# Attention of 1,024 queries over 6,404 keys: 27 of 400 four-head exponential steps on VectorE, over eight passes

## What was changed

Scores of 27 of the 400 steps (one key tile, four heads, one query half) no longer go into the tiles that ScalarE takes. TensorE writes each of their 108 chunks alone into the value bank that the running pass doesn't use. VectorE splits off an exponent by an addition of a large constant and multiplies a polynomial by it (`split_exponent`, `pair_until`), and TensorE later takes the value products of these steps from VectorE's buffer, with a scaled copy of V. What is left is 1,500 chunks in 500 tiles. There are now eight passes (a group of heads and one query half each), four for the first half of the queries and then four for the second; each pass loads the key segments anew, by one transfer a segment whose source rows are repeated. V stands once in SBUF, nine columns a head (eight and a one). The queries are stored and loaded in another order and all four groups stay resident. After the fourth pass the output projection, the residual, the layer norm and the first layer of the main branch for the first half of the queries run between the tiles of the later passes. The layer norm's square root before the feed-forward layers and the gate's exponential become powers on GpSimd. The last bias is added to the residual once, in place of eight products with a row of ones, and the output leaves in three pieces.

```diff
+QSCALE = SCALE / (4.0 * math.log(2.0))
+ESCALE = 4.0 * math.log(2.0)
...
+MAGIC = 1.5 * 2.0 ** 21 + 0.25 * 383
+C5 = 1.3595107320097566
+R0 = 0.7929909
+A1, B1 = 0.17040694762516811, 1.272584845263978
+A2, B2 = -1.1993498695574036, 0.7288907538224542
...
+PASSES = [(g, half) for half in range(NHALF) for g in range(NG)]
+NP = len(PASSES)
...
+D_PLAN = [
+    (0, 49, (22, 26, 30, 33), 46),
+    (0, 48, (37, 41, 44, 48), 61),
+    (1, 34, (52, 56, 60, 69), 81),
...
+DKT = [[kt for p, kt, _, _ in D_PLAN if p == q] for q in range(NP)]
+STEPS = [(p, kt) for p in range(NP) for kt in range(FULL + 1) if kt not in DKT[p]]
+CHUNKS = [(n, j) for n, (_, kt) in enumerate(STEPS) for j in (range(GH) if kt < FULL else [None])]
+NT = len(CHUNKS) // CPT
+assert len(CHUNKS) % CPT == 0
...
+def pv_bank(p):
+    return p % 2
...
+            rows = k_dram[GH * PASSES[p][0]:GH * (PASSES[p][0] + 1), :, :, a:b].rearrange("j a d n -> (j a d) n")
+            sp.dma_start(region_k[:, a:b], rows.unsqueeze(1).broadcast_to([P // PARTS, PARTS, b - a])).then_inc(kst_in[s], 16)
...
+                for p in range(1, NP):
                     for s in range(NSEG):
-                        chunks = (s + 1) * SEG_T * NHALF * GH if s < NSEG - 1 else CH_G
-                        sp.wait_ge(scores_ready, (g - 1) * TL_G + (chunks - 1) // CPT + 1)
-                        load_k(sp, g, s)
-                    if g + 1 < NG:
-                        load_q(sp, g + 1)
+                        sp.wait_ge(scores_ready, tile_of_segment(p - 1, s) + 1)
+                        if spare_of_segment(p - 1, s):
+                            sp.wait_ge(spare_psum, spare_of_segment(p - 1, s))
+                        load_k(sp, p, s)
...
+                for t in range(NT):
                     act.wait_ge(scores_ready, t + 1)
                     if t >= NPR:
-                        g, i = divmod(t - NPR, TL_G)
-                        act.wait_ge(pv_done, g * QD_G + CHUNKS[g][CPT * i + CPT - 1][3] + 1)
-                    act.activation(probs[:, t % NPR, :], ps[slot_of_tile(t) % NSB][:, :], ACT.Exp, scale=SCALE).then_inc(exp_ready, 1)
+                        act.wait_ge(pv_done, values_through(t - NPR))
+                    act.activation(probs[:, t % NPR, :], ps[t % NSB][:, :], ACT.Exp, scale=ESCALE).then_inc(exp_ready, 1)
...
+            act.wait_ge(pre_taken, CB)
+            act.activation(hid[0][:, :, 0:BANK], pre[:, :, :], ACT.Gelu_apprx_tanh).then_inc(main0_ready, 1)
...
+            def first_half_main(link):
+                take_first_attT()
+                residual(0, po[EPI_BANK][:, :], link)
+                dve.wait_ge(std_ready, 2)
+                scale_rows(halves[0])
+                dve.wait_ge(xnT_psum, NHALF + 1)
+                v.tensor_copy(xnT[:, 0:BANK], po[EPI_BANK][:, :]).then_inc(xnT_ready, 1)
+                dve.wait_ge(xnT_ready, NHALF + 1)
+                link(v.tensor_reduce(msum[:, 0:1], xnT[:, 0:BANK], AX.X, ALU.add))
+                for cb in range(CB):
+                    dve.wait_ge(pre_psum, cb + 1)
+                    v.tensor_scalar(pre[:, cb, :], po[EPI_BANK][:, :], b1T[:, E * CB + cb:E * CB + cb + 1], None,
+                                    ALU.add).then_inc(pre_taken, 1)
...
+                def split_exponent(c, n):
+                    i, m = divmod(c, 2)
+                    part = slice(m * BANK, (m + 1) * BANK)
+                    src = po[1 - pv_bank(pass_at(SPARE[n][0]))][:, :]
+                    dve.wait_ge(spare_psum, n + 1)
+                    d_count(("u", c), v.tensor_scalar(du[:, i % 2, part], src, MAGIC, None, ALU.add))
+                    pair_until(i - 1, 1 + 3 * m)
+                    dve.wait_ge(d_step, d_mark["u", c])
+                    v.scalar_tensor_tensor(df[:, i % 2, part], du[:, i % 2, part], MAGIC, src,
+                                           ALU.subtract, ALU.subtract).then_inc(spare_taken, 1)
+                    pair_until(i - 1, 3 + 3 * m)
+                def pair_until(i, stage):
+                    if i < 0:
+                        return
+                    u, f, q = du[:, i % 2, :], df[:, i % 2, :], dq[:, :]
+                    d, half = divmod(i, 2)
+                    res = dres[:, d % 2, half * 2 * BANK:(half + 1) * 2 * BANK]
+                    while d_stage[i] < stage:
+                        d_stage[i] += 1
+                        if d_stage[i] == 1:
+                            dve.wait_ge(d_step, d_mark["u", 2 * i + 1])
+                            dve.wait_ge(spare_taken, SPARE_OF["score", 2 * i + 1] + 1)
+                            d_count(("e", i), v.tensor_scalar(u.bitcast(U32), u.bitcast(U32), 23, None, ALU.logical_shift_left))
+                        elif d_stage[i] == 2:
+                            if d >= 2:
+                                dve.wait_ge(pv_done, VALUES_OF_D[d - 2] + 1)
+                            if half == 0:
+                                p, kt, _, _ = D_PLAN[d]
+                                heads = slice(GH * PASSES[p][0], GH * (PASSES[p][0] + 1))
+                                v.tensor_scalar(vd[:, d % 2, :].rearrange("p (h m) -> p h m", m=V9), v9[:, kt, heads, :],
+                                                C5, None, ALU.mult)
+                            d_count(("q1", i), v.scalar_tensor_tensor(res, f, A1, f, ALU.add, ALU.mult))
+                        elif d_stage[i] == 3:
+                            d_count(("q2", i), v.scalar_tensor_tensor(q, f, A2, f, ALU.add, ALU.mult))
+                        elif d_stage[i] == 4:
+                            dve.wait_ge(d_step, max(d_mark["q1", i], d_mark["e", i]))
+                            d_count(("p1", i), v.scalar_tensor_tensor(res, res, B1, u, ALU.add, ALU.mult))
+                        elif d_stage[i] == 5:
+                            dve.wait_ge(d_step, max(d_mark["p1", i], d_mark["q2", i]))
+                            d_count(("p2", i), v.scalar_tensor_tensor(res, q, B2, res, ALU.add, ALU.mult))
+                        else:
+                            dve.wait_ge(d_step, d_mark["p2", i])
+                            v.scalar_tensor_tensor(res, f, R0, res, ALU.subtract, ALU.mult).then_inc(d_ready, 1)
...
+                def score_tile(t):
+                    if t >= NSB:
+                        pe.wait_ge(exp_ready, t - NSB + 1)
+                    for m in range(CPT):
+                        n, j = CHUNKS[CPT * t + m]
+                        last = scores(ps[t % NSB][:, m * BANK:(m + 1) * BANK], *STEPS[n], j)
+                    last.then_inc(scores_ready, 1)
+                def spare_job(n):
+                    t, kind, i = SPARE[n]
+                    if n:
+                        pe.wait_ge(spare_taken, n)
+                        if SPARE[n - 1][1:] == ("tokens", LAST_OF_HALF[0]):
+                            pe.wait_ge(pre_taken, CB)
+                    if kind == "tokens":
+                        pe.wait_ge(o_taken, i + 1)
+                        dst = po[1 - pv_bank(i + 1)]
+                        for a in range(QT // 2):
+                            last = tr(dst[:, a * P:(a + 1) * P], oraw[:, i % 2, a * P:(a + 1) * P], ident[:, :])
                     else:
-                        pe.wait_ge(exp_ready, nth + 1)
-                def score_tile(t):
-                    g, i = divmod(t, TL_G)
-                    slot = slot_of_tile(t)
-                    free_slot(slot)
-                    for m in range(CPT):
-                        kt, half, j, _ = CHUNKS[g][CPT * i + m]
-                        if kt < FULL and kt % SEG_T == 0 and half == 0 and j == 0:
-                            pe.wait_ge(kst_in[kt // SEG_T], 16 * GH * PARTS * (g + 1))
-                        if CPT * i + m == 0:
-                            pe.wait_ge(qst_in[g % 2], 16 * GH * SLOTS * (g // 2 + 1))
-                        if g == 0 and kt == FULL and half == 0:
-                            pe.wait_ge(ktail_in, 16 * NG * GH * PARTS)
-                        queries = slice(half * BANK, (half + 1) * BANK)
-                        dst = ps[slot % NSB][:, m * BANK:(m + 1) * BANK]
-                        if kt < FULL:
-                            r = slice(QUAD * j, QUAD * (j + 1))
-                            last = mm(dst, kst[r, kt * P:(kt + 1) * P], qst[r, g % 2, queries], start=True, stop=True)
-                        else:
-                            last = mm(dst, ktail[:, g, :], qst[:, g % 2, queries], start=True, stop=True)
-                    last.then_inc(scores_ready, 1)
-                def values_step(g, n):
-                    kt, half = STEPS[g][n]
-                    first = all(h != half for _, h in STEPS[g][:n])
-                    last_one = all(h != half for _, h in STEPS[g][n + 1:])
-                    if half == 0 and kt < FULL and kt % SEG_T == 0:
-                        pe.wait_ge(vst_ready, g * NSEG + kt // SEG_T + 1)
-                    if g >= 1 and first:
```

(189 more changed lines are left out.)

340 lines of the change are left out of this document (179 added, 161 removed).

## What the kernel has to compute

```python
def attn(query, key_value, Wq, bq, Wk, bk, Wv, bv, Wo, bo):   # 16 heads of 8 channels
    q = (query @ Wq + bq).reshape(B, Nq, H, D).transpose(0, 2, 1, 3)
    k = (key_value @ Wk + bk).reshape(B, Nkv, H, D).transpose(0, 2, 1, 3)
    v = (key_value @ Wv + bv).reshape(B, Nkv, H, D).transpose(0, 2, 1, 3)
    s = jnp.clip(jnp.einsum('bhqd,bhkd->bhqk', q, k) * D ** -0.5, -CLAMP, CLAMP)
    attn = jax.nn.softmax(s, axis=-1)
    return jnp.einsum('bhqk,bhkd->bqhd', attn, v).reshape(B, Nq, Cq) @ Wo + bo
...
x = x + attn(layernorm(x), ctx_768, ...)        # x: (1, 1024, 128), ctx_768: (1, 6404, 96)
x = x + ffn(layernorm(x), ...)   # gelu main branch 128-512-128, plus the top 2 of 8 experts,
                                 # chosen from the mean row, mixed by alpha
```

## Where the time went without the edit

| | before |
|---|---|
| median of 3 runs | 855.08 us |
| the profiled execution's own time | 855.05 us |
| its span in the profile | 853.3 us |
| ScalarE busy | 775.5 us (91%) |
| TensorE matmuls busy | 751.9 us (88%) |
| VectorE busy | 80.0 us (9%) |
| GpSimd busy | 21.8 us (3%) |
| mean granted TensorE clock | 0.987 |

### Profiler output for the unedited kernel

One profiled execution on the slowest core, in us unless ns is written; L12 is line 12 of the kernel. 1 busy time (PEld: TensorE's weight loads), 2 busy tenths in 40 slices (PEclk: granted clock), 3 DMA queues, 4 the chain that ended last, 5 costly groups with the idle time before them and its releaser, 6 DMA issues.

```text
span 853.3 us, 12912 instructions
## 1 busy us (share of the span) xinstructions
PE 751.9 (88%) x5352; PEld 241.4 (28%) x5352; DVE 80.0 (9%) x231; ACT 775.5 (91%) x636; POOL 21.8 (3%) x35
## 2 busy tenths in 40 slices
PE   3989888888898888888988888888988899888798
PEld 2652222222222222222222222222222223222467
DVE  6631220000010000000100000000100001000300
ACT  2769999999999999999999999999999999999450
POOL 9000000000000000000000000000000000000000
PEclk9999999999999999999999999999999999999799
DMA  5234441300011000011100011000000000000010
GB/s 176 82 103 121 118 130 25 81 16 16 17 41 28 20 17 17 16 24 24 36 21 16 17 22 26 16 17 16 17 1 1 2 1 1 1 1 1 3 50 25
DMA packets 20713, 29.04 MB, mean 34 GB/s; under 512 B 7830, under 2 KB 11276, under 8 KB 20652
## 3 DMA queue, kind: packets, MB, share of 16 engines
q1 hardware_dynamic: 19628, 27.40, 12.7%
q0 software_dynamic: 480, 0.66, 0.3%
q10 hardware_dynamic: 544, 0.12, 0.1%
HBM read 20.02 MB, written 8.13 MB: 33 GB/s over the span
## 4 chain that ended last, share of the span: by engine, by line
PE 42%; ACT 33%; issue 22%; DVE 1%; DMA 1%; SPq 0%; ACTq 0%
ACT region_ctxT L430 33%; PE po L913 19%; PE ps L894 12%; PE ps L995 3%; PE po L1007 3%; PE po L795 1%; PE ps L784 1%; DVE xn L514 1%; PE po L916 1%; DMA region_ctx<-in_ctx 1%; PE ps L772 1%; PE po L1010 0%; PE ps L896 0%; PE po L814 0%; PE ps L856 0%
## 5 line engine op out<-in xcount | busy, mean ns | idle before, releaser
L430 ACT ACTIVATE region_ctxT<-ps 128x1536 f32<-128x1536 f32 x536 | 723.0, 1675 | 8.6 <-PE ps L894 8.1
L913 PE MATMUL po<-region_ctxT,region_v 128*32 128x512 f32 x3200 | 427.0, 606 | 0.2 <-ACT region_ctxT L430 0.2
L894 PE MATMUL ps<-qst,region_k 32*128 32x512 f32 x1600 | 268.9, 493 | 76.1 <-ACT region_ctxT L430 75.9
L894 PEld LDWEIGHTS ps<-qst,region_k 32*128 32x128 f32 x1600 | 104.3, 181 | 445.8 <-ACT region_ctxT L430 436.9
L913 PEld LDWEIGHTS po<-region_ctxT,region_v 128*32 128x32 f32 x3200 | 63.0, 108 | 100.2 <-issue 97.3
L623 DVE COPY region_v<-vall 128x160 f32<-128x160 f32 x40 | 12.6, 318 | 405.8 <-PE po L913 402.5
L285 ACT ACTIVATE region_ctxT<-ps 96x512 f32<-96x512 f32 (+1 forms) x13 | 7.6, 582 | 13.5 <-PE ps L772 13.5
L772 PE MATMUL ps<-ident,region_ctx 128*96 128x128 f32 x50 | 9.4, 324 | 6.7 <-DMA region_ctx<-in_ctx 6.7
L658 DVE COPY region_kT<-po 128x512 f32<-128x512 f32 x2 | 1.4, 692 | 145.3 <-PE po L916 82.5
L784 PE MATMUL ps<-region_ctxT,wk_sb 96*128 96x512 f32 (+1 forms) x26 | 14.4, 652 | 0.0
L298 ACT ACTIVATE vall<-po 128x512 f32<-128x512 f32 (+1 forms) x13 | 7.5, 585 | 7.1 <-PE po L795 7.1
(11 more groups left out here) (163 smaller groups left out, 204.6 us busy)
## 6 DMA issues: line engine op xcount, KB each, us to landing
region_k<-k_dram SPq DMA_DIRECT2D x320, 40.0 KB, 1.9
k_dram<-kparts SPq DMA_DIRECT2D x18, 320.0 KB, 3.4
qst<-q_dram SPq DMA_DIRECT2D x64, 32.0 KB
region_ctx<-in_ctx SPq DMA_DIRECT2D x2, 624.0 KB, 8.5
q_dram<-region_k SPq DMA_DIRECT2D x2, 512.0 KB, 4.1
k_dram<-kparts SPq DMA_DIRECT2D x2, 322.0 KB, 3.3
region_ctx<-in_ctx SPq DMA_DIRECT2D x1, 576.0 KB, 6.8
xres<-in_x SPq DMA_DIRECT2D x1, 512.0 KB, 4.3
```

The source lines that it names most:

```text
L430: act.activation(probs[:, t % NPR, :], ps[slot_of_tile(t) % NSB][:, :], ACT.Exp, scale=SCALE).then_inc(exp_ready, 1)
L894: last = mm(dst, kst[r, kt * P:(kt + 1) * P], qst[r, g % 2, queries], start=True, stop=True)
L913: last = mm(po[half][QUAD * j:QUAD * (j + 1), :], vst[:, kt, QUAD * j:QUAD * (j + 1)], src, start=first, stop=last_one, skip_group_check=True)
```

## Forecast, written ahead of the run

The prediction took ScalarE's exponentials to bound the loop, with TensorE close behind. From 855.1 us it took 48.6 for fewer tiles, added 15.5 for stalls and took 8 for the tail: 814 us, likeliest 813, range 798 to 832 us.

## On the chip

The edit saved 2.8% of the run time.

The changed kernel takes 830.74 us (median of 4 runs, 828.91 to 834.79) against 855.0 us for the one before: a ratio of 0.9722, 95% interval 0.9694 to 0.9751. The profiled execution took 830.38 us, with a span of 828.6 us.

What follows compares the result with a forecast made beforehand.

Steps and rivals of the forecast that it cites:

- What bounds the loop: Attention loop: ScalarE still leads, 674.5 us against about 671 us for TensorE; 36 fewer tiles are worth 48.6 us.
- What is given back in the loop: Attention loop: 0.5 us of stall in each of 27 moved steps plus 2 us at the passes, 15.5 us.
- The lump on TensorE: Moved steps: four value matmuls (1.11 us for eight records) atop a normal tile stall 0.5 us a step with two score buffers.
- VectorE on time: Between closest moved steps: at most 20.2 us of work against 19 to 20 us; expected to fit through some shorter operations.
- The term for the pass ends: Ends of the loop's passes: 2 us of stall for all of them together.
- The strongest way to the other side: Loop: TensorE waits half a microsecond before 108 single scores, key loads come late, about 868 us; chance of slower 0.05.
- The tail: After the loop: bias products go and four first-layer matmuls move away, some normalisation gets exposed; 8 us saved.
- four first-layer matmuls that leave the tail: Tail after the loop: these matmuls, 6.45 us at their first appearance, move into the loop.

## Review

### Why the prediction was right in direction and range, and where its terms were off

- **What bounds the loop, right.** ScalarE was said to stay the pace setter, with 500 exponentials in place of 536 worth 48.6 us. The exponentials start every 1.331 us in both kernels, and ScalarE's busy time in them fell from 723.0 to 680.2 us. With VectorE's arithmetic and TensorE's moved products both cut short, the loop (first to last exponential) went from 731.6 to 687.1 us, so nearly the whole 48.6 us are there to be had.
- **What is given back in the loop, mis-sized: this is the term that failed.** It was put at 15.5 us (0.5 us for each of 27 moved steps, 2 us for all the pass ends). The loop took 716.8 us, 33.8 us more than 731.6 - 48.6 = 683.0 us. The main cause of the measured outcome is this: ScalarE has 36 fewer exponentials to do, worth 48.6 us, and about 30 us of that are lost again because TensorE's scores come late. One part is TensorE's own lump of extra value products, the other its waits for VectorE, and they are nearly equal: 13.5 us less with the moved steps' value products cut short, 13.7 us less with VectorE's arithmetic cut, 30.2 us less with both. The rest is what the eight passes and the first half's layers cost in the loop: with no step moved it took 736.1 us, 4.5 us over the kernel before.
- **The lump on TensorE, right in mechanism and size.** Four more value products behind those of a normal step were said to cost 0.5 us of stall a step, 13.5 us in all. With these products over 64 of 512 columns the kernel took 817.25 us, 13.5 us less than 830.74. That the two figures are the same is partly luck: in the profiles, the loss in the loop fell by 14.8 us and the tail grew by 1.6 us, and single steps in the changed kernel lose from nothing to about 1 us.
- **VectorE on time, wrong in part.** It was said to fit between moved steps if some operations were shorter. Between steps it does: one moved step takes 8 reads of PSUM at 0.68 to 0.69 us, ten operations at 1.214 to 1.225 us, two at 0.683 us and one of 0.175 us, some 19.2 us where the closest steps leave 19 to 20 us. What was left out is that the same engine, in order, also copies a pass's sums, for which TensorE waits, and that the last step's products stood six tiles behind its last score. The term for the pass ends was furthest off, 2 us for all of them: against the pitch of 1.331 us an exponential, 18.2 us were lost behind the seven pass ends, and 8.2 us behind the three group ends of the kernel before, so about 10 us more. TensorE waited 6.4 us at pass ends and 2.9 us at the last step, and ScalarE lost more than that behind each. With VectorE's arithmetic cut to about half, the kernel took 817.0 us, 13.7 us less, and the losses behind the pass ends fell to about 10 us. TensorE's clock has a part in that price, which no run takes alone: the granted clock was 0.56 from 324.15 to 328.00 us, behind a pass-end wait, and 0.51 from 747.5 to 754.5 us, at the last step, and with VectorE's arithmetic cut it was 1.00 from 62 to 755 us. With only the last step's products moved from tile 486 to 492 it took 826.72 us, 4.0 us less. The arithmetic was the same there, so the place was the fault.
- **The strongest way to the other side didn't happen.** It was that TensorE would stand before each of the moved steps' 108 score writes until VectorE had read the bank, and that key loads would come late in the first pass (868 us). The waiting was on the other side: VectorE waited 136.7 us in all for these scores, and TensorE's waits from 51.8 to 770 us name neither one of these writes nor a key load.
- **The tail, nearly right.** 8 us were forecast, and it shrank by 6.5 us, from 66.5 to 60.0 us. The 6.45 us read for four first-layer matmuls that leave the tail were taken at a granted clock of 0.57; the next eight records of such matmuls took 3.63 us at a clock of 1.00 soon after, so their work was priced too high. The stretches of the kernel before (us, length, then busy us of PE, PEld, DVE, ACT and POOL, then the granted clock):

```profile
797.81:804.26 6.45, 6.45 (x10) 2.82 (x11) 2.35 (x14) 2.86 (x4) 0.00 (x0) 0.57 0.00 0
805.87:809.50 3.63, 3.63 (x10) 1.72 (x11) 1.62 (x11) 3.58 (x6) 0.00 (x0) 1.00 0.02 5
```

Less work for TensorE in the tail brought the experts' weights onto the path. The chain of waits of the changed kernel (start us, us, what) shows them released by the load of the expert biases, where before TensorE was still multiplying:

```profile
781.67 1.01 POOL rstd L454
...
794.40 2.57 DMA b2rows<-in_b2e
797.01 7.13 PE ps L1164 x16
```

- **A term that was missing.** The exponentials start 3.4 us earlier, at 51.76 in place of 55.15 us; which part of the change brings this was not tested. Without losses one exponential follows another every 1.331 us; what the starts lose beyond that pitch is 51.2 us after and 17.8 us before, 33.4 us more. With 855.1 - 47.9 (36 tiles at 1.331 us) + 33.4 - 6.5 (tail) - 3.4 (start) one gets 830.7 us. The forecast of 813 us was 18 us low, by about as much as the 33.4 us exceed the 15.5 us forecast; the smaller misses and the missing term cancel. The time lies inside the range of 798 to 832 us only by a little.

### What to carry to other kernels

When work is moved off the pacing engine, price the moved pieces by their place and not by the mean slack: with two buffers, a lump of 1.05 us on an engine with about 0.14 us of slack a tile (76.1 us of waiting over 536 tiles in the kernel before) cost 0.5 us on average over 27 times. An engine that takes on long work must still do its short, urgent jobs at once; look in its program order at what stands ahead of each job that another engine waits for, above all at the ends of passes and at the last piece. Cutting the helper's arithmetic to about half gave 13.7 us here, as much as the lump's 13.5. The helper's total (here 67% busy) tells nothing about that.

### What the runs showed of the hardware

A wait on TensorE cost more than its length. Ahead of the last moved step's products it waited 2.87 us, and the granted clock fell while it waited. The stretches of the changed kernel (us, length, then busy us of PE, PEld, DVE, ACT and POOL, then the granted clock):

```profile
730.00:747.50 17.50, 15.77 (x122) 3.84 (x118) 16.08 (x19) 17.04 (x13) 0.00 (x0) 1.00 0.00 1
747.50:749.90 2.40, 0.00 (x0) 0.00 (x0) 2.33 (x2) 0.61 (x1) 0.00 (x0) 0.53 0.00 0
749.90:754.50 4.60, 4.58 (x22) 0.74 (x22) 0.00 (x0) 1.45 (x1) 0.00 (x0) 0.51 0.02 4
754.50:760.00 5.50, 5.26 (x43) 1.30 (x47) 0.00 (x0) 5.09 (x4) 0.00 (x0) 1.00 0.00 0
```

Clocks of 0.53 and 0.51 mean that these stretches were nearly all at 1.2 in place of 2.4 GHz. The timeline shows the eight records of a value step at 1.90 us twice, and at 1.05 us again from 754.78 us:

```profile
749.92 1.90 PE L1089 MATMUL po<-dres,vd 128*9 128x512 f32 x8 [2.87 <-DVE dres L776]
...
752.48 1.90 PE L1089 MATMUL po<-region_ctxT,v 128*9 128x512 f32 x8
...
754.78 1.05 PE L1089 MATMUL po<-region_ctxT,v 128*9 128x512 f32 x8
```

ScalarE thus lost 5.7 us behind a wait of 2.87 us. The Trainium skill, page "TensorE: Matmul & The Clock Gate", section "Part 1: The HAM clock gate", calls the throttled clock the default that activity releases; the trace agrees, with half speed from within the wait and full speed again once matmuls had run from 749.92 to 754.5 us.

Not every wait did this. Behind the pass-end wait of 2.35 us the clock stayed at 1.00 (236.70 to 245.00 us); behind a shorter one of 1.56 us it was 0.56 (324.15 to 328.00 us). With only the last step's products moved, the first of these waits, 2.33 us there, was followed by a clock of 0.52 (238.0 to 241.5 us). So the same wait in the same place can cost more in one run than in another.

Over 1,024 elements of 32 bits in SBUF VectorE's shift, which reads one tensor, took 683 ns, and the operations with two tensor operands took 1,214 to 1,225 ns. The Trainium skill, page "VectorE: DVE Perf Modes", section "Mode 2×_2P — use both read ports for one tensor", says that an operation with a single tensor can stream it through both ports; the trace agrees by these numbers. VectorE's pass over PSUM cost 0.68 to 0.69 us for 512 elements with one or two tensors alike.
